# A four-layer graph network on eight cores: loads in another order, layer 0's attention vectors spread by a product with ones, k's copy on ScalarE, the last pair finished graph by graph

**Trace summary.** One profiled execution on the slowest core, in us unless ns is written; L12 is line 12 of the kernel. 1 busy time (PEld: TensorE's weight loads), 2 busy tenths in 40 slices (PEclk: granted clock), 3 DMA queues, 4 the chain that ended last, 5 costly groups with the idle time before them and its releaser, 6 DMA issues.

```text
span 218.7 us, 3794 instructions; the slowest of 8 cores (211.6 to 218.7 us)
## 1 busy us (share of the span) xinstructions
PE 199.6 (91%) x1335; PEld 172.4 (79%) x1344; DVE 146.8 (67%) x405; ACT 131.7 (60%) x411; POOL 94.8 (43%) x119
## 2 busy tenths in 40 slices
...
DVE  0469299993869999868766627561441466998984
ACT  2252485352766974888999979999776534422210
...
GB/s 135 230 334 303 320 282 33 0 0 3 0 1 1 3 1 3 0 3 0 0 0 3 1 0 4 0 0 3 0 0 3 0 0 3 0 0 0 0 96 97
DMA packets 5394, 10.20 MB, mean 47 GB/s; under 512 B 512, under 2 KB 3840, under 8 KB 4864
## 3 DMA queue, kind: packets, MB, share of 16 engines
...
HBM read 8.92 MB, written 1.05 MB: 46 GB/s over the span
## 4 chain that ended last, share of the span: by engine, by line
PE 70%; DVE 15%; DMA 6%; SPq 3%; issue 2%; ACT 1%; POOL 1%; POOLq 0%; DVEq 0%
PE ps L879 15%; PE ps L873 9%; PE ps L875 9%; PE ps L874 9%; PE ps L892 7%; DVE scrap L585 6%; DMA xt<-in_x_t 6%; PE ps L975 4%; PE ps L868 3%; PE ps L985 2%; DVE s1min L727 2%; PE ps L1134 2%; PE ps L1092 2%; PE ps L1034 2%; DVE pT L739 2%
## 5 line engine op out<-in xcount | busy, mean ns | idle before, releaser
L353 POOL TENSOR_TENSOR n_ve<-n_mv,eps_t 128x2 f32<-128x2 f32 x20 | 4.1, 204 | 65.2 <-DVE n_mv L677 65.2
L322 POOL TENSOR_TENSOR hT_lo<-he,hT_hi 128x512 fp32r<-128x512 f32 x16 | 20.4, 1288 | 23.1 <-ACT hT_hi L381 23.1
L785 DVE SCALAR_TENSOR_TENSOR he<-he,ps 128x512 f32<-128x512 f32 x16 | 11.0, 687 | 15.7 <-ACT he L381 15.7
L390 ACT ACTIVATE m<-m,top 128x128 f32<-128x128 f32 x48 | 18.6, 402 | 1.0 <-DVE top L668 1.0
L873 PE MATMUL ps<-hT_hi,wh_lo 128*128 128x256 f32 x64 | 18.9, 295 | 0.1
L873 PE MATMUL ps<-wout_hi,hT_lo 128*128 128x258 f32 x64 | 18.4, 288 | 0.0
L875 PE MATMUL ps<-wout_hi,hT_hi 128*128 128x258 f32 x64 | 18.1, 283 | 0.0
L874 PE MATMUL ps<-wout_lo,hT_hi 128*128 128x258 f32 x64 | 18.1, 282 | 0.0
L875 PE MATMUL ps<-hT_hi,wh_hi 128*128 128x256 f32 x64 | 18.0, 282 | 0.0
L874 PE MATMUL ps<-hT_lo,wh_hi 128*128 128x256 f32 x64 | 18.0, 282 | 0.0
L892 PE MATMUL ps<-x1T,wqkvo 128*128 128x256 f32 x64 | 17.7, 434 | 0.0
...
## 6 DMA issues: line engine op xcount, KB each, us to landing
...
```

The source lines that it names most:

```text
L322: nc.gpsimd.tensor_tensor(g.hT[1][:, h], g.he[:, h % 2].rearrange("p (c n) -> p c n", c=C), f(g.hT[0][:, h]), ALU.subtract).then_inc(S["h_ ...
L390: made = nc.scalar.activation(m[:, k], m[:, k], ACT.Exp, bias=small(0)[:, k:k + 1], scale=-1.0, accum_out=small(1)[:, k:k + 1])
L785: V.scalar_tensor_tensor(g.he[:, h % 2], g.he[:, h % 2], -1.0, g.bank(h % 2), ALU.add, ALU.max).then_inc(S["h_f"], 1)
```

**Starting point.**

| | us |
|---|---|
| median of three runs (lowest, highest) | 219.3 (218.75, 219.56) |
| the profiled execution, its own time | 220.42 |
| its span on the slowest core, core 6 | 218.7 |
| spans of the eight cores | 211.6 to 218.7 |
| TensorE busy on core 6 | 199.6 (91% of the span) |
| VectorE / ScalarE / GpSimd busy | 146.8 / 131.7 / 94.8 |
| moved by DMA | 10.20 MB, 8.92 of it read |

**Computes.**

```python
# layer 0: one attention head with additive logits
Wh = x @ W;  logits = leaky((Wh @ a_src)[:, :, None] + (Wh @ a_dst)[:, None, :], 0.2)
out = softmax(where(adj == 0, -inf, logits)) @ Wh
# layer 1: eight heads of 32
q, k, v = split_heads(h @ Wq.T + bq), split_heads(h @ Wk.T + bk), split_heads(h @ Wv.T + bv)
out = softmax(where(adj == 0, -inf, q @ k.T * scale)) @ v;  out @ Wo.T + bo
# layer 2: four additive heads with elu, a fifth head over their output, an FFN with its own layernorm
h = elu(gat_heads(x, adj, W_heads, a_heads));  out = elu(gat_heads(h, adj, W_out, a_out))
y = relu(out @ w1 + b1) @ w2 + b2 + out;  layernorm(y) * gamma + beta
# layer 3: a weighted neighbour sum
out = deg * (x @ Wi.T + b) + adj @ (x @ Wj.T)
```

**Change tried.**

- SyncE's loads: the transposed x of pairs 2 and 3 come before or right behind the weights of q, k and v. Wo is a load of its own. Layer 2's weights `Wh` come before `Wout`. Of the rows only `bo` comes early, the rest and the transposed adjacency come last.
- `att0` is no longer loaded (256 KB). ScalarE's queue loads its one row (`att0_row`, 2 KB) as its first load; TensorE multiplies a column of ones by it, and ScalarE copies the result out of PSUM. This takes the place of two of the four products by zeros.
- The scaling of bq moves from VectorE to ScalarE, ahead of the copy of W0. The transposed adjacency moves from ScalarE's queue to SyncE's.
- k's copy moves from VectorE to ScalarE.
- `rows` is split: `bo` early, b2 and b3 (`brows`) late. `adjt` is a step of its own.
- For the last pair, `am`, `n4`, `n4b` and the store run graph by graph, with each graph's product in a bank of its own.
- The lists of `ORDER` for TensorE, VectorE, ScalarE and GpSimd are new.

```diff
-        wh_0.0 wh_1.0 wc.0 g0a.0 wh_0.1 wh_1.1 pt0.0 g0a.1 av0.0 wh_0.2 wh_1.2 wh_0.3 wh_1.3 pt0.1 g0a.2 g0a.3 x1T.0 av0.1 q.0
...
+        wh_0.0 wh_1.0 wh_0.1 wc.0 wh_1.1 g0a.0 wh_0.2 wh_1.2 g0a.1 pt0.0 g0a.2 av0.0 wh_0.3 wh_1.3 pt0.1 pt0.2 g0a.3 av0.1
...
-        UNITS, WARM = 15, 4
+        UNITS, WARM = 15, 2
...
-        adj_i, adjt_i = (at(3, 9, n, [P, 2, P], I32)[:, k] for k, n in enumerate(("adj_i", "adjt_i")))
+        adj_i = at(3, 9, "adj_i", [P, P], I32)
+        att0_row, ones_row = at(2, 12, "att0_row", [1, 2 * D]), at(2, 13, "ones_row", [1, P])
...
+                if g.last:
+                    for b in range(G):
+                        sp.wait_ge(S["t_x"], b + 1)
+                        sp.dma_start(out_v[g.i][:, b], g.xo[:, b]).then_inc(S["out"], 16)
+                    return
...
-            sp.dma_start(att0[:].rearrange("p k d -> p (k d)"), att_rows[:, 0:2 * D]).then_inc(S["att0_in"], 16)
...
-            sp.dma_start(wqkvo[:].rearrange("p k c d -> p (k c d)"), weight("Wq", 4 * C * D)).then_inc(S["Wqkvo_in"], 16)
+            load_t(turns[2])
+            sp.dma_start(wqkvo[:, 0:3].rearrange("p k c d -> p (k c d)"), weight("Wq", 3 * C * D)).then_inc(S["Wqkv_in"], 16)
+            load_t(turns[3])
...
-            sp.dma_start(rowsb[:], rows).then_inc(S["rows_in"], 16)
-            load_t(turns[2])
+            sp.dma_start(rowsb[:, 0], rows[:, 0]).then_inc(S["bo_in"], 16)
...
-            load_t(turns[3])
...
+            sp.dma_start(Wo.rearrange("p c d -> p (c d)"), weight("Wo", C * D)).then_inc(S["Wo_in"], 16)
+            sp.dma_start(raw_Wh[:].rearrange("p h c d -> p (h c d)"), weight("Wh", H2 * C * D)).then_inc(S["Wh_in"], 16)
+            sp.dma_start(att_h[:].rearrange("p k d -> p (k d)"), att_rows[:, 4 * D:]).then_inc(S["attH_in"], 16)
...
-            sp.dma_start(raw_Wh[:].rearrange("p h c d -> p (h c d)"), weight("Wh", H2 * C * D)).then_inc(S["Wh_in"], 16)
-            sp.dma_start(att_h[:].rearrange("p k d -> p (k d)"), att_rows[:, 4 * D:]).then_inc(S["attH_in"], 16)
+            sp.dma_start(rowsb[:, 1:], rows[:, 1:]).then_inc(S["rows_in"], 16)
...
+            sp.dma_start(adjt_i[:], adj_t).then_inc(S["adjt_in"], 16)
...
-            sp.wait_ge(S["out"], 16 * NG)
+            sp.wait_ge(S["out"], 16 * (NG + G - 1))
...
+            nc.gpsimd.memset(ones_row[:], 1.0).then_inc(S["ones_row"], 1)
...
+                if g.first:
+                    pool.wait_ge(S["rows_in"], 16)
...
+                    if g.last and k == 4:
+                        for b in range(G):
+                            pool.wait_ge(S["t_st"], 2 * b + 2)
+                            nc.gpsimd.tensor_tensor(g.ve[:, k, b:b + 1], g.mv[:, k, b, 1:2], eps_t[:, 0:1], ALU.add).then_inc(S["t_rs"], 1)
+                            pool.wait_ge(S["t_rs"], 2 * b + 1)
+                            nc.gpsimd.tensor_tensor(g.rs[:, k, b:b + 1], g.ve[:, k, b:b + 1], pow_t[:, 0:1], ALU.pow).then_inc(S["t_rs"], 1)
+                        return
...
+            act.dma_start(att0_row[:], att_rows[0:1, 0:2 * D]).then_inc(S["att0_in"], 16)
...
-            act.dma_start(adj_i, adj).then_inc(S["adj_in"], 16)
-            act.dma_start(adjt_i, adj_t).then_inc(S["adj_in"], 16)
+            act.dma_start(adj_i[:], adj).then_inc(S["adj_in"], 16)
...
+                act.wait_ge(S["att0_ps"], 1)
+                copy(att0[:].rearrange("p k d -> p (k d)"), ps[:, 2 * NG - 1]).then_inc(S["att0"], 1)
+                act.wait_ge(S["cols_in"], 16)
+
+                copy(colsb[:, BQ], colsb[:, BQ], scale=-SCALE).then_inc(S["bq_ok"], 1)
...
+            def k(g):
+                act.wait_ge(S["k_ps"], g.all)
+                for t in range(C):
+                    made = copy(g.kk[:, t], g.bank(1, slice(t * G * P, (t + 1) * G * P)), bias=colsb[:, BK, t:t + 1])
+                made.then_inc(S["k"], 1)
+
...
-                "W0": W0_, "wh_0": wh_(0), "wh_1": wh_(1), "wc": wc, "g0b": g0b, "g0c": g0c, "x1T": x1T, "q": q, "v": v,
+                "W0": W0_, "wh_0": wh_(0), "wh_1": wh_(1), "wc": wc, "g0b": g0b, "g0c": g0c, "x1T": x1T, "q": q, "k": k, "v": v,
...
-                dve.wait_ge(S["adj_in"], 32)
-                link(V.tensor_copy(adj_f, adj_i))
+                dve.wait_ge(S["adj_in"], 16)
+                link(V.tensor_copy(adj_f, adj_i[:]))
...
-                V.tensor_copy(ADJT[:], adjt_i).then_inc(S["masks"], 1)
-
-                dve.wait_ge(S["cols_in"], 16)
-                V.tensor_scalar(colsb[:, BQ], colsb[:, BQ], -SCALE, None, ALU.mult).then_inc(S["bq_ok"], 1)
+
+            def adjt(g):
+                dve.wait_ge(S["adjt_in"], 16)
+                V.tensor_copy(ADJT[:], adjt_i[:]).then_inc(S["adjt"], 1)
...
+                dve.wait_ge(S["bo_in"], 16)
+                link(V.tensor_scalar(rowsb[:, 0], rowsb[:, 0], lone[:], None, ALU.add))
+                dve.sem_inc(S["rows_ok"], 1)
+
+            def brows_(g):
...
-                V.tensor_copy(brows_hi[:, 1], rowsb[:, _ROWS.index("b3")])
-                link(V.tensor_scalar(rowsb[:, 0], rowsb[:, 0], lone[:], None, ALU.add))
-                dve.sem_inc(S["rows_ok"], 1)
+                link(V.tensor_copy(brows_hi[:, 1], rowsb[:, _ROWS.index("b3")]))
...
+                    if g.last and k == 4:
+                        for b in range(G):
+                            dve.wait_ge(S["t_rs"], 2 * b + 2)
+                            V.tensor_scalar(g.xo[:, b], g.xo[:, b], g.mv[:, k, b, 0:1], g.rs[:, k, b:b + 1], ALU.subtract, ALU.mult) \
+                             .then_inc(S["t_x"], 1)
+                        return
...
-            def k(g):
-                dve.wait_ge(S["k_ps"], g.all)
-                if g.first:
-                    dve.wait_ge(S["cols_in"], 16)
-                for t in range(C):
-                    made = V.tensor_scalar(g.kk[:, t], g.bank(1, slice(t * G * P, (t + 1) * G * P)), colsb[:, BK, t:t + 1], None, ALU.add)
-                made.then_inc(S["k"], 1)
-
...
+                if g.first:
+                    dve.wait_ge(S["rows_in"], 16)
...
+            def am_last(g):
+
+                dve.wait_ge(S["x3m"], g.all)
+                for b in range(G):
+                    dve.wait_ge(S["am_ps"], g.i + b + 1)
+                    V.tensor_tensor(g.xo[:, b], ps[:, b, 0:D], g.x3d[:, b], ALU.add).then_inc(S["t_y"], 1)
+                    dve.wait_ge(S["t_y"], b + 1)
+                    V.bn_stats(g.bn[:, 4, b], g.xo[:, b]).then_inc(S["t_st"], 1)
+                    dve.wait_ge(S["t_st"], 2 * b + 1)
+                    V.bn_aggr(g.mv[:, 4, b], g.bn[:, 4, b]).then_inc(S["t_st"], 1)
+
...
+                if g.last:
+                    return am_last(g)
...
+                if g.last:
+                    return
...
-                "masks": masks, "W0": W0_, **{f"Wh{h}": Wa_(h) for h in range(H2)},
+                "masks": masks, "W0": W0_, "adjt": adjt, "brows": brows_, **{f"Wh{h}": Wa_(h) for h in range(H2)},
...
-                "g0b": g0b, "g0c": g0c, "pt0": pt0, "av0": av0, "n0": n0, "k": k, "s0": scores(0), "s1": scores(1),
+                "g0b": g0b, "g0c": g0c, "pt0": pt0, "av0": av0, "n0": n0, "s0": scores(0), "s1": scores(1),
...
-                        pe.wait_ge(S["Wqkvo_in"], 16)
+                        pe.wait_ge(S["Wqkv_in"], 16)
...
+                if g.first:
+                    pe.wait_ge(S["Wo_in"], 16)
...
-                    pe.wait_ge(S["masks"], 3)
+                    pe.wait_ge(S["adjt"], 1)
...
-                for b in range(G):
-                    made = T_.matmul(g.bank(1, slice(b * D, (b + 1) * D)), ADJT[:], g.mj[:, b], start=True, stop=True)
-                made.then_inc(S["am_ps"], 1)
+                if g.last:
+
+                    pe.wait_ge(S["y4"], 1)
+                for b in range(G):
+                    made = T_.matmul(ps[:, b, 0:D] if g.last else g.bank(1, slice(b * D, (b + 1) * D)), ADJT[:], g.mj[:, b], start=True, stop=True)
+                    if g.last:
+                        made.then_inc(S["am_ps"], 1)
+                if not g.last:
+                    made.then_inc(S["am_ps"], 1)
...
+
+            pe.wait_ge(S["ones_row"], 1)
+            pe.wait_ge(S["att0_in"], 16)
+            T_.matmul(ps[:, 2 * NG - 1], ones_row[:], att0_row[:], start=True, stop=True).then_inc(S["att0_ps"], 1)
```

More of the change, by code:

```diff
@@ new lines @@
+        g2d1.3 hT0.2 hT1.2 gx0.3 hT2.1 gx1.3 hT2.2 hT3.1 hT3.2 hT0.3 hT1.3 wh3_0.0 wh3_1.0 hT2.3 hT3.3 wh3_0.1 wh3_1.1 g3a.0
+        wh3_0.2 wh3_1.2 pt3.0 g3a.1 g3a.2 wh3_0.3 av3.0 pt3.1 wh3_1.3 o3T.0 pt3.2 g3a.3 av3.1 f1.0 pt3.3 av3.2 av3.3 o3T.1
+        f2.0 f1.1 o3T.2 o3T.3 f2.1 f1.2 f1.3 f2.2 f2.3 x3T.0 mj.0 mi.0 x3T.1 am.0 mj.1 mi.1 x3T.2 am.1 mj.2 mi.2 x3T.3 am.2
+        mj.3 mi.3 am.3""",
+    "DVE": """
+        W0.0 masks.0 g0b.0 g0c.0 pt0.0 g0b.1 g0b.2 av0.0 n0.0 g0c.1 pt0.1 g0c.2 n0b.0 pt0.2 rows.0 g0b.3 av0.1 n0.1 g0c.3
+        av0.2 n0b.1 n0.2 n0b.2 pt0.3 s0.0 Wout0.0 Wout1.0 Wout2.0 Wout3.0 e0.0 e1.0 av0.3 n0.3 s0.1 n0b.3 p0.0 p1.0 Wh0.0
```

(11 more changed lines are left out.)

57 lines of the change are left out of this document (22 added, 35 removed).

**Predicted.** TensorE was taken to bound the kernel, 199.6 of 218.7 us on core 6. 211.7 - 2.6 + 0.8 - 2.2 - 1.1 - 0.8 = 205.8, plus 1.0 and 1.7: 208.5, taken as 208.0; range 204.8 to 213.3.

**Effect.** The kernel now needs 3.4% less time.

| | before | after |
|---|---|---|
| time, median (range) | 219.4 us (218.8 to 219.6) | 212.1 us (211.7 to 212.7), four runs |
| ratio of the runs | | 0.966, 95% interval 0.962 to 0.970 |
| profiled execution | 220.4 us | 212.1 us, span 210.3 on core 1 |
| forecast | | 208.0 us, range 204.8 to 213.3 |

The account below looks back on a forecast made before the run.

Parts of the forecast that it names:

- Loads: SyncE's queue: pair 2's x lands some 7 us earlier, removing core 5's wait, -2.6 us; bounds 0 and 2.6.
- Splits and `Wout`: Splitting weight and row loads, and loading `Wout` behind `Wh`, costs nothing.
- Start: Before W0's copy: ScalarE waits for colsb until 9.9 us, VectorE's masks come earlier; net +0.8 us, bounds -0.9 and +3.9.
- rival 1: Clock falls at the start behind the long wait at colsb, costing about 1.7 us: 209.7 us; chance 0.20.
- 1.0 us that I allowed for the slowest core: Added to the sum of 205.8 because cores differ in when their loads land.
- k's copy: On ScalarE instead of VectorE, it no longer makes TensorE wait: -2.2 us; bounds 0 and 2.5.
- VectorE's relief: Copies leave VectorE and `Wout` products speed up, so half of the 2.2 us waits for pT go: -1.1 us.
- End: Behind TensorE's last product: graph-by-graph addition, scaling and store save 0.8 us; bounds 0 and 1.3.
- Rivals 2 to 5: Attention-stage clock fall 212.3 (0.20); ScalarE bound 211.4 (0.07); loads no earlier 213.1 (0.04); k behind exponentials, slower (0.03).
- rival 4: Loads are no earlier because eight cores share the memory: 213.1 us; chance 0.04.
- The signs: If right: no waits for x or k, spans within 3 us, clocks over 0.985, pair 0's first scores near 31 us.

Follow-up runs that it names:

- run 5: Changed kernel with SyncE's loads in the old order (splits kept) and bq scaled in front of q of pair 0: 212.5 us.
- run 4: Changed kernel with SyncE's loads in the old order, splits kept, the wait for colsb still ahead of W0's copy: 214.9 us.
- run 12: Changed kernel with two fillers, bq scaled late, pair 2's scaling before the last x3d, att0's row on SyncE's queue, W0 first on ScalarE's: 206.7 us.
- run 1: Changed kernel with ScalarE scaling bq in front of q of pair 0, no longer ahead of W0's copy: 208.3 us, ratio 0.946.
- run 7: Kernel before with only k's copy moved to ScalarE: 218.6 us, one execution at 213.8, against 219.9 beside it.
- run 6: Changed kernel with bq scaled in front of q and k's copy back on VectorE, at places of the new order: 216.8 us.
- run 8: Changed kernel with two fillers, bq scaled late, GpSimd's low parts of Wout and half of Wh early between the probabilities: 215.5 us.

**Why the prediction was right or wrong.**

- **Loads: right, on its own terms.** 2.6 us of waiting, 1.7 of low clock where it follows; run 5 has 4.2 for both. What I had not seen is that the same order also brings `colsb` forward, by 3 us on core 1 (run 4).
- **Splits and `Wout`: nothing, as said.** No wait of TensorE leads back to them; no run takes the splits back, so a small cost is not excluded. The 2.0 us for each load that I set against this, from the Trainium skill (DMA: Bandwidth & Descriptors, Anatomy of one DMA), is measured there on DMAs issued from GpSimd; the loads here are issued by SyncE and ScalarE.
- **Start: the step that failed, in its price.** I had colsb at 9.9 us, by the load in whose place it now stands, and +0.8. It came at 8.8 to 11.2, and TensorE went on at 9.6 to 12.0 us, where I had 10.0 to 10.7. The product with ones I had put at nothing, since TensorE waits for W0 anyway. But its row made W0 the second load of the queue: the first products start at 5.8 to 7.6 us, before at 5.2 to 6.3, and run 12 shows what the first place gives back. And they run at about half rate on all eight cores, before on three; I take that to be the halved warm-up. The larger miss is what stood as rival 1, with 0.20: that the long wait leaves TensorE at the low level. Four of eight cores had it in the profiled execution. There the rate did not fall, which is how rival 1 has it: their first products took 3.78 us, so it had not risen yet, and it stayed low behind the gap. I priced it at 1.7 us, from a stretch of 5 us at 0.66; the rows show 3.9 on core 1. Its consequence is what happened, at more than twice its price. The 1.0 us that I allowed for the slowest core was for late landings alone, and these took 2.4 on core 1. Run 1 measures the whole wait for colsb at 3.8, most of the 4.1 that the forecast missed. That run 1's 208.3 lies beside my 208.0 is partly luck, since the last two terms below miss in opposite directions.
- **k's copy: right in place, its size open.** The wait of 2.2 us is gone. What that is worth in time run 7 can't say, and in the new order my places on VectorE cost 8.5 (run 6), since all four pairs wait there and the clock falls behind.
- **VectorE's relief: right in direction, size off.** I took half of 2.2 us; nearly the whole, 2.0, went. Which part of the relief did it stays open. In run 8 VectorE's products are 2.9 us slower beside GpSimd and pT's wait doesn't come back, so the slower products alone are not shown to be the cause; what that run costs comes from GpSimd's own place in the order, which I had not considered.
- **End: mis-sized.** 0.8 predicted, 0.18 measured (6.37 to 6.20). I compared one graph's half with the whole, and overlooked that the new order of VectorE puts pair 2's scaling in front of it. The order that I had before me showed it.
- **Rivals 2 to 5** did not happen. The clock is 1.00 from 20 to 200 us on all eight cores, and no wait of size leads to a k or v copy behind the exponentials. (For rival 4 I misread a row: in the sixth and seventh slice the rate was 220 and 228 GB/s; it is over 230 from the eighth on the earlier trace rows.)
- **The signs.** The clocks are over 0.985, but the spans lie 6.3 us apart and not within 3, and pair 0's first scores start at 29.3 to 35.6 us and not near 31: both from the start.

Runs 5, 6 and 8, each with one part taken back, cost 4.2, 8.5 and 7.1 us, 19.8 in sum, while the kernel before is only some 12 us from run 1 (220.5 and 208.3). The places in runs 6 and 8 are not those of the kernel before, so their costs are not what the change gained by these parts. What a part is worth in the new order and in the old are two numbers (for k: 8.5, and 1.3 by the medians of run 7, which is not clear of noise).
